# Gate weights at the end of the slot, statistics of new rows first, and column copies on ScalarE in the expert stage

**Profiler page.** The page is one execution under the profiler, slowest core; times in us unless marked ns, Lnnn a source line. Parts: engine busy times, 40 slices in busy tenths (PEclk is TensorE's granted clock), DMA queues, the critical chain, the costliest instruction groups (busy, mean ns, idle before and its releaser), DMA issues.

```text
span 1168.8 us, 36515 instructions
## 1 busy us (share of the span) xinstructions
PE 1073.1 (92%) x11605; PEld 888.2 (76%) x11605; DVE 909.4 (78%) x3685; ACT 665.1 (57%) x1721; POOL 500.5 (43%) x973
## 2 busy tenths in 40 slices
PE   4399999999999999999999999999982999999997
PEld 3277777777777777777777777777652999999997
DVE  6646888888888888888888888888864777777776
ACT  1136666666666666666666666666651555555554
POOL 2113444444444445444444534544442444444444
PEclk9569999999999999999999999999995999999999
DMA  8011222322322322321211211221003877777774
GB/s 259 25 42 47 75 71 86 123 84 86 124 85 84 125 84 84 123 74 57 85 57 57 84 59 57 78 65 37 19 26 91 229 225 221 220 203 223 225 217 115
DMA packets 69785, 126.55 MB, mean 108 GB/s; under 512 B 12122, under 2 KB 36357, under 8 KB 69600
## 3 DMA queue, kind: packets, MB, share of 16 engines
q1 hardware_dynamic: 40992, 71.30, 21.1%
q10 hardware_dynamic: 18400, 33.21, 10.2%
q0 software_dynamic: 10208, 19.71, 4.6%
HBM read 100.63 MB, written 25.10 MB: 108 GB/s over the span
## 4 chain that ended last, share of the span: by engine, by line
PE 42%; DVE 28%; issue 12%; POOL 8%; DVEq 6%; ACT 3%; DMA 1%; POOLq 0%; ACTq 0%; SPq 0%
PE ps L943 10%; PE ps L903 6%; PE ps L917 5%; DVEq L846 4%; PE ps L1005 4%; DVE patches L850 4%; PE ps L1069 4%; POOL rstd L393 4%; DVE patches L853 4%; DVE patches L859 3%; DVE kside L731 3%; ACT xn L469 3%; PE ps L983 2%; DVE stats L625 2%; PE ps L1064 2%
## 5 line engine op out<-in xcount | busy, mean ns | idle before, releaser
L787 DVE TENSOR_REDUCE rowmax<-ps 98x4 f32<-98x784 f32 x256 | 247.5, 967 | 82.8 <-PE ps L943 78.9
L536 ACT ACTIVATE room<-ps 98x784 f32<-98x784 f32 x256 | 210.7, 823 | 101.4 <-PE ps L950 94.6
L943 PE MATMUL ps<-kside,qside 18*98 18x196 f32 x2048 | 237.3, 350 | 2.3 <-DVE kside L652 1.4
L950 PE MATMUL ps<-qside,kside 18*98 18x196 f32 x2048 | 233.0, 345 | 0.3 <-ACT room L536 0.3
L558 ACT ACTIVATE room<-ps,room 128x128 f32<-128x128 f32 x500 | 142.8, 368 | 130.4 <-PE ps L1094 129.5
L389 POOL TENSOR_SCALAR shift<-mv 98x2 f32<-98x2 f32 x128 | 29.2, 228 | 385.5 <-DVE mv L630 380.6
L445 POOL DMA_INDIRECT h_out<-patches,room x125 | 121.5, 972 | 151.0 <-DVE patches L862 143.3
L943 PEld LDWEIGHTS ps<-kside,qside 18*98 18x98 f32 x2048 | 151.5, 162 | 41.1 <-issue 27.8
L903 PE MATMUL ps<-patches,wtok_s 128*128 128x196 f32 x768 | 158.0, 344 | 8.9 <-DMA ident<-consts_in 8.4
L415 POOL DMA_INDIRECT xsort<-room,pos_i x128 | 128.7, 1005 | 70.9 <-ACT room L469 42.3
L950 PEld LDWEIGHTS ps<-qside,kside 18*98 18x98 f32 x2048 | 149.1, 159 | 1.3 <-ACT room L536 1.0
(11 more groups left out here) (151 smaller groups left out, 1979.8 us busy)
## 6 DMA issues: line engine op xcount, KB each, us to landing
patches<-x_in SPq DMA_DIRECT2D x64, 588.0 KB, 4.0
room<-wexp_in ACTq DMA_DIRECT2D x125, 258.0 KB
room<-xsort SPq DMA_DIRECT2D x125, 130.0 KB, 3.4
w_s<-w_in SPq DMA_DIRECT2D x28, 256.0 KB, 4.4
b_s<-b_in SPq DMA_DIRECT2D x28, 128.0 KB, 4.6
xsort<-room,pos_i POOLq DMA_INDIRECT x128, 4.4
h_out<-patches,room POOLq DMA_INDIRECT x125
xsort<-filler SPq DMA_DIRECT2D x1, 1950.0 KB, 10.3
```

Source lines behind the costliest of these rows:

```text
L536: nc.scalar.activation(probs[:, h:h + 2].rearrange("p h c n -> p h (c n)"), ps[0:HALF, S2:S2 + 2, 0:2 * N], ACT.Exp, scale=float(HD) ** -0 ...
L787: v.tensor_reduce(rowmax[:, img.ring2].rearrange("p c h f -> p h c f")[:, 2 * p:2 * p + 2, :, ROW_MAX], ps[0:HALF, S1:S1 + 2, 0:2 * N].rea ...
L943: last_ = mm(ps[0:HALF, S1 + j, c * N:(c + 1) * N], qside[part, rows_.ring, g, half], kside[part, rows_.ring, g, :], start=True, stop=True)
L950: last_ = mm(ps[0:HALF, S2 + j, c * N:(c + 1) * N], kside[part, turned_.ring, g, half], qside[part, turned_.ring, g, :], start=True, stop= ...
```

**Old kernel.**

- time, median of 3 runs: 1166.63 us
- the profiled execution: time / span: 1170.78 us / 1168.8 us
- busy: TensorE / weight loads / VectorE / ScalarE / GpSimd: 92% / 76% / 78% / 57% / 43%
- mean granted TensorE clock: 0.963 of full speed
- stretch 500 to 780 us (images): TensorE / VectorE / ScalarE busy: 270.04 / 237.06 / 178.37 of 280 us
- stretch 900 to 1000 us (chunks): TensorE / weight loads / VectorE / ScalarE busy, DMA share: 98.41 / 94.16 / 70.85 / 53.90 of 100 us, 0.80
- line 558 (gelu, ScalarE), x500: 142.8 us busy, 368 ns each, 130.4 us idle before, 129.5 of it for TensorE line 1094

**Task.**

```python
h = patches(x) @ w.T + b                       # 768 -> 128 for each token
n = layernorm(h)
q, k, v = n @ q_w.T + q_b, n @ k_w.T + k_b, n @ v_w.T + v_b      # 8 heads of 16
scores = q @ k.T / sqrt(16) + col_bias         # col_bias from the edge list, one per key and head
h = h + softmax(scores) @ v @ o_w.T + o_b
f = layernorm(h)
gate = softmax(relu(f @ gw1 + gb1) @ gw2 + gb2)          # 8 experts
top_w, top_idx = top_k(gate, 2);  top_w = softmax(top_w)
out = sum over the two experts e of  top_w[e] * (gelu(f @ we1[e] + be1[e]) @ we2[e] + be2[e])
return h + out                                 # hidden width of an expert: 256
```

**Patch.** In the first stage the VectorE work of step 6 starts with the statistics of the new rows (i0). The gate arithmetic of image t-7 moves from step 5 to the end of step 7, interleaved with the computation of the row positions. Its sign comes from a comparison on VectorE, where GpSimd computed a difference before, and one multiplication is folded into a fused operation. The exponential of the gate's odds moves on ScalarE from step 7 to step 0 of the next slot, and the three VectorE operations behind it from step 0 to step 1. In the second stage the copy of the transposed columns from PSUM moves from VectorE to ScalarE, behind the four gelus; two waits are dropped from TensorE's program, and two others are merged into one ahead of the output layer.

The diff without its two hunks of declarations (the tile `later` and its semaphore go, `turned_rec` and `turned_ready` come):

```diff
@@ -415,12 +415,6 @@
                         pool.indirect_dma_start(
                             xsort, bass.IndirectOffsetOnAxis(ap=pos_i[:, i8.ring, c:c + 1], axis=0),
                             xs[:, i8.ring, c, :], None).then_inc(rows_sent[i8.ring], 16)
-                if i7.live:
-
-                    pool.wait_ge(top_f_ready, i7.n + 1)
-                    wait(pool, gate_d_ready, i7.n)
-                    nc.gpsimd.tensor_tensor(later[:], top_f[:, :, 1], top_f[:, :, 0], ALU.subtract).then_inc(
-                        later_ready, 1)
                 if i1.live:
 
                     pool.wait_ge(xn_ready, 2 * (i1.n + 1))
@@ -470,18 +464,18 @@
                                              sems[1], 1)
 
             def slot(t, it):
-                i0, i1, i2, i3, i4, i5, i6, i7 = (Image(t, it, lag, NB) for lag in range(8))
+                i0, i1, i2, i3, i4, i5, i6, i7, i8 = (Image(t, it, lag, NB) for lag in range(9))
                 for s in range(H):
                     if s == 3 and i7.live:
 
                         act.wait_ge(gate_d8_ready, i7.n + 1)
                         nc.scalar.activation(gate_e[:], gate_e[:], ACT.Exp).then_inc(gate_e_ready, 1)
-                    if s == 7 and i7.live:
-                        act.wait_ge(gate_d_ready, i7.n + 1)
-                        nc.scalar.activation(odds[:], gate_d[:], ACT.Exp, scale=2.0).then_inc(odds_ready, 1)
                     if s == 0 and i1.live:
                         wait(act, xncols_done, i1.n)
                         normed(i1, lambda c: xn[:, c], lambda c: tile_rows(i1.n)[:, c], rstd, shift, (shift_ready, xn_ready))
+                    if s == 0 and i8.live:
+                        act.wait_ge(gate_d_ready, i8.n + 1)
+                        nc.scalar.activation(odds[:], gate_d[:], ACT.Exp, scale=2.0).then_inc(odds_ready, 1)
                     if s == 7 and i4.live:
 
                         act.wait_ge(pv_done, 2 * (i4.n + 1))
@@ -550,6 +544,11 @@
                 act.dma_start(wring[:, ring], wexp[bass.ds(p, 1)].rearrange("o p w -> p (o w)")).then_inc(
                     w_loaded[ring], 16)
 
+            def turned(c):
+                act.wait_ge(xg_T, c + 1)
+                wait(act, hid_done, c - 2)
+                nc.scalar.activation(xg_cols[:, c % 3], ps[:, XBANKS[c % 2], 0:CH], ACT.Copy).then_inc(xg_ready, 1)
+
             def gelu(c):
                 r3, ring = c % 3, c % WR
                 wait(act, y_done, c - 2)
@@ -557,6 +556,8 @@
                 for j in range(4):
                     nc.scalar.activation(hid[:, r3, j], ps[:, HBANKS[r3], j * CH:(j + 1) * CH], ACT.Gelu,
                                          bias=wring[:, ring, 2 * HID + j:2 * HID + j + 1]).then_inc(hid_ready, 1)
+                if c + 2 < NCH:
+                    turned(c + 2)
                 if c + AHEAD < NCH:
                     load(c + AHEAD)
 
@@ -566,6 +567,8 @@
             act.wait_ge(pv_done, 2 * NB)
             for c in range(AHEAD):
                 load(c)
+            turned(0)
+            turned(1)
             chunks(gelu)
 
         @block.vector
@@ -672,15 +675,6 @@
                         dve.wait_ge(gate2_done, i7.n + 1)
                         v.tensor_tensor(logits[:, i7.ring], ps[0:HALF, PROJ, 2 * D:2 * D + 2 * NE].rearrange(
                             "p (c e) -> p c e", c=2), gb2_s[:], ALU.add).then_inc(logits_ready, 1)
-                    if s == 0 and i8.live:
-
-                        n, pair_w = i8.n, xs[:, i8.ring]
-                        dve.wait_ge(odds_ready, n + 1)
-                        v.tensor_scalar(odds1[:], odds[:], 1.0, None, ALU.add).then_inc(odds_step, 1)
-                        dve.wait_ge(odds_step, n + 1)
-                        v.reciprocal(pair_w[:, :, W_LO], odds1[:]).then_inc(w_ready, 1)
-                        dve.wait_ge(w_ready, 2 * n + 1)
-                        v.tensor_tensor(pair_w[:, :, W_HI], odds[:], pair_w[:, :, W_LO], ALU.mult).then_inc(w_ready, 1)
                     if s == 1 and i7.live:
 
                         dve.wait_ge(logits_ready, i7.n + 1)
@@ -692,6 +686,15 @@
                             v.max_index(top_i[:, c], top[:, i7.ring, c], logits[:, i7.ring, c]).then_inc(top_i_ready, 1)
                         v.tensor_tensor(gate_e[:], top[:, i7.ring], top[:, i7.ring, :, 0:1].to_broadcast([HALF, 2, NE]),
                                         ALU.subtract).then_inc(gate_d8_ready, 1)
+                    if s == 1 and i8.live:
+
+                        n, pair_w = i8.n, xs[:, i8.ring]
+                        dve.wait_ge(odds_ready, n + 1)
+                        v.tensor_scalar(odds1[:], odds[:], 1.0, None, ALU.add).then_inc(odds_step, 1)
+                        dve.wait_ge(odds_step, n + 1)
+                        v.reciprocal(pair_w[:, :, W_LO], odds1[:]).then_inc(w_ready, 1)
+                        dve.wait_ge(w_ready, 2 * n + 1)
+                        v.tensor_tensor(pair_w[:, :, W_HI], odds[:], pair_w[:, :, W_LO], ALU.mult).then_inc(w_ready, 1)
                     if s == 2 and i5.live:
 
                         dve.wait_ge(sums_T, i5.n + 1)
@@ -730,6 +733,11 @@
                         else:
                             v.tensor_tensor(kside[:, i1.ring].rearrange("p g n -> p (g n)"), ps[:, PROJ, 0:2 * N],
                                             k_add[:].rearrange("p g n -> p (g n)"), ALU.add).then_inc(k_ready, 2)
+                    if s == 6 and i0.live:
+                        dve.wait_ge(h_ready, i0.n + 1)
+                        norm_stats(tile_rows(i0.n), stats_ready, stats)
+                        wait(dve, shift_ready, i0.n)
+                        norm_aggr(i0, (stats_ready, mv_ready), stats, mv)
                     if s == 6 and i7.live:
 
                         n, r = i7.n, i7.ring
@@ -738,21 +746,6 @@
                         dve.wait_ge(base_ready, n + 1)
                         v.tensor_tensor(place[:, 0], ranks[0:HALF, 0], base[0:HALF, r, 0], ALU.add).then_inc(place_ready, 1)
                         v.tensor_tensor(base[:, r, 1], ranks[:, 2], base[:, r, 0], ALU.add).then_inc(base_mid, 1)
-                    if s == 5 and i7.live:
-
-                        n = i7.n
-                        dve.wait_ge(gate_e_ready, n + 1)
-                        v.tensor_reduce(gate_sum[:], gate_e[:], AX_X, ALU.add).then_inc(gate_step, 1)
-                        dve.wait_ge(later_ready, n + 1)
-                        v.tensor_scalar(sign[:], later[:], 0.0, 0.5, ALU.is_gt, ALU.subtract).then_inc(sign_ready, 1)
-                        dve.wait_ge(gate_step, 3 * n + 1)
-                        v.reciprocal(gate_rec[:], gate_sum[:]).then_inc(gate_step, 1)
-                        dve.wait_ge(gate_step, 3 * n + 2)
-                        dve.wait_ge(sign_ready, n + 1)
-                        v.tensor_tensor(gate_rec[:], gate_rec[:], sign[:], ALU.mult).then_inc(gate_step, 1)
-                        dve.wait_ge(gate_step, 3 * n + 3)
-                        v.scalar_tensor_tensor(gate_d[:], gate_e[:, :, 1], -1.0, gate_rec[:], ALU.add,
-                                               ALU.mult).then_inc(gate_d_ready, 1)
                     if s == 6 and i5.live:
                         dve.wait_ge(o_done, i5.n + 1)
                         dve.wait_ge(ob_added, i5.n + 1)
@@ -764,11 +757,6 @@
                         v.tensor_tensor(place[:, 1], ranks[0:HALF, 1], base[0:HALF, r, 1], ALU.add).then_inc(place_ready, 1)
                         v.tensor_tensor(base[:, (r + 1) % RING, 0], ranks[:, 3], base[:, r, 1],
                                         ALU.add).then_inc(base_ready, 1)
-                    if s == 6 and i0.live:
-                        dve.wait_ge(h_ready, i0.n + 1)
-                        norm_stats(tile_rows(i0.n), stats_ready, stats)
-                        wait(dve, shift_ready, i0.n)
-                        norm_aggr(i0, (stats_ready, mv_ready), stats, mv)
                     if s == 7 and i5.live:
                         dve.wait_ge(h2_ready, i5.n + 1)
                         norm_stats(xs[:, i5.ring, :, D:2 * D], stats2_ready, stats2)
@@ -789,12 +777,26 @@
                                             ps[0:HALF, S1:S1 + 2, 0:2 * N].rearrange("p b (c n) -> p b c n", c=2),
                                             AX_X, ALU.max).then_inc(max_ready, 1)
                     if s == 7 and i7.live:
-                        dve.wait_ge(pos_mid, i7.n + 1)
+
+                        n = i7.n
+                        dve.wait_ge(gate_e_ready, n + 1)
+                        v.tensor_reduce(gate_sum[:], gate_e[:], AX_X, ALU.add).then_inc(gate_step, 1)
+                        v.tensor_tensor(sign[:], top_f[:, :, 0], top_f[:, :, 1], ALU.is_lt).then_inc(sign_ready, 1)
+                        dve.wait_ge(gate_step, 2 * n + 1)
+                        v.reciprocal(gate_rec[:], gate_sum[:]).then_inc(gate_step, 1)
+                        dve.wait_ge(pos_mid, n + 1)
```

(28 more changed lines are left out.)

**Predicted.** TensorE was taken to set the pace of the image stage, with one stop per image, and to be nearly full in the expert stage. 1166.6 - 35 - 6 gave about 1125 us, range 1106 to 1148.

**Outcome.** The kernel now needs 3.3% less time.

| | before | after |
|---|---|---|
| time, median | 1168.82 us (1166.04 to 1184.02, 4 runs) | 1131.33 us (1124.29 to 1141.0, 4 runs) |
| ratio, 95% interval | | 0.9674 [0.963, 0.9718] |
| span of the profiled execution | 1168.8 us | 1127.9 us |
| one slot of the first stage, mean from the 7th to the 63rd transpose of normalised rows | 12.59 us | 12.11 us |
| last transpose of normalised rows starts at | 831.06 us | 802.59 us |

The kernel became 3.3% faster. The spans differ by 40.9 us: 28.5 us came in the first stage (831.06 minus 802.59), 12.4 us in the expert stage (256.94 minus 244.50), and nothing between the two (69.5 and 69.6 us). Two runs lie in a slower state (over 1.5% above the fastest of their kernel), which the ratios leave out: 1184.02 us before, and 1143.75 us with the statistics put back, further down.

What follows compares the result with a forecast made beforehand.

Steps and rivals of the forecast that it cites:

- 35 us from the first stage: First stage, TensorE's stop ahead of the transpose of normalised rows: 0.55 us of 0.73 regained for 63 images, 35 us.
- 6 us from the expert stage: Expert stage, copy of the columns moved from VectorE to ScalarE: 0.05 us for each of 125 chunks, 6 us.
- TensorE stops once an image because the statistics come late, and the stop will vanish: First stage: TensorE's transpose waits on the chain from VectorE's statistics, losing 0.44 to 0.73 us per image; the stop should vanish.
- The chain gains up to 1.7 us, more than the stop: First stage: statistics take the gate arithmetic's place, at 510.68 instead of 512.40, so the chain gains up to 1.7 us.
- The operation off GpSimd and the one off VectorE are worth nothing: First stage: one small VectorE operation and one on GpSimd go too, worth nothing on this path.
- In the expert stage VectorE's loop is the limit: Expert stage: VectorE never waits for TensorE; losing the copy returns some 0.2 us per chunk, but TensorE is nearly full.
- ScalarE might become the limit of that stage: Expert stage, strongest opposing case: ScalarE's work takes 2.4 us against 2.05 a chunk, loses 44 us, kernel ends at 1176 us.

**Why the prediction was right, and where its terms were off.**

The forecast was 1125 us (1106 to 1148), made of 35 us from the first stage and 6 us from the expert stage; the kernel took 1131.33 us against 1168.82. The main cause of the gain is that the statistics of the new rows on VectorE come earlier behind the key bias sum `kside`: they began 1.86 us behind its start before the change and begin 0.48 us behind it now. With that the chain of statistics, GpSimd's reciprocal root, ScalarE's normalisation and TensorE's transpose no longer ends last, and the slot fell from 12.59 us to TensorE's own 12.11 us, 28.5 us for the stage. The second cause is the copy of the columns, which left VectorE, 12.4 us. With the statistics back behind the ranks and the residual sum, the gate arithmetic back in step 5, and all else of the change kept, the slot was 12.59 us again and the kernel took 1151.37 us; with the copy alone put back on VectorE it took 1143.8 us, 12.5 us above the changed kernel.

The two terms add up to 41 us, and the profiled spans differ by 40.9 us (the medians by 37.5). That is luck in part, since two errors cancel: the first stage was put 6.5 us too high, the expert stage 6.4 us too low.

- **TensorE stops once an image because the statistics come late, and the stop will vanish.** Right. TensorE was busy for 270.04 of 280 us before and for 250.00 of 250 after, and its wait ahead of that transpose is gone.
- **0.55 us of the stop for each of 63 images, 35 us.** Too large; this is the mis-sized term. The slot lost 0.47 us, and 56 slots and the last one paid, not 63: the first six distances between transposes don't have the stop. The stage fell by 28.5 us. The forecast took its value between TensorE's recorded idle time, 0.44 us a slot, and the weight-load queue's, 0.73. The first was nearly right. The second overstates the loss: the queue is idle for 0.26 us ahead of that transpose with TensorE full, and 0.73 minus 0.26 is 0.47.
- **The chain gains up to 1.7 us, more than the stop.** Right in kind. The 1.7 us were read in a long slot, 12.9 us, of which there were four in 63; most took 12.56 us, and the statistics there came 1.38 us earlier. That is 0.9 us more than was needed, so either move was enough: with the statistics alone put back the slot was 12.12 us, with the gate arithmetic alone put back 12.12 us as well. The two moves don't add. The first takes the gain, the second gives margin (0.9 us in place of 0.2), which shows only in rare slots: two were 0.1 us long with either block put back.
- **The operation off GpSimd and the one off VectorE are worth nothing.** Right for GpSimd's: with the two VectorE blocks put back, but that operation still gone and the odds and weights still late, the slot was as before. That a small VectorE operation goes was a misreading: the gate arithmetic has five VectorE operations before and after, and the instruction count fell by 3685 - 3560 = 125, the copies of the chunks.
- **In the expert stage VectorE's loop is the limit, the copy gives it 0.2 us back, and 0.05 us of that shows, as TensorE is nearly full.** The limit is right, both sizes are off. VectorE's loop got 0.10 us shorter, not 0.2: it started its first b2 operation every 2.05 us at the median before and every 1.96 us after. The copy took 0.28 us, but part of it lay beside the reading of a register for the next chunk, and without it VectorE's idle time ahead of that operation grew from 0.37 to 0.47 us. All of the 0.10 us came through, 12.4 us over 124 chunks, because TensorE was not nearly full: it does a chunk in 1.89 us where nothing holds it up (in 10 of 124 chunks before the change, in 41 after), and its busy time of 98 in 100 us hid that, since its records overlap.
- **Fewer waits in TensorE's queue.** The forecast gave them no term. With TensorE's waits put back the kernel took 1128.97 us: none was due.
- **ScalarE might become the limit of that stage.** It didn't: with the copy it still waits for TensorE ahead of the gelus, 0.58 and 0.73 us in two chunks of the timeline, 83.4 us in all by the page, where it was 130.4.

**What to carry to other kernels.**

A stop on a full engine is worth its own length and not the length by which the chain to it is cut: here 1.38 us of relief gave 0.47 us a slot, and either of two moves would have given all of it. Take the length of such a stop from the mean period of the loop over many rounds, and from how much longer its weight-load queue idles there than elsewhere, not from one round. Count only the rounds that have the stop.

An instruction taken off the engine that sets the pace of a loop gives back only what of it stands in the chain: here 0.10 us of a copy of 0.28, since a register was being read beside it. And before trusting a busy share near 100% as "full", look for the shortest round of the loop: it was 1.89 us where the mean was 2.07.

**What the runs showed of the hardware.**

- **The spread of the runs goes with TensorE's granted clock.** After the change the runs took 1124.29, 1129.74, 1132.91 and 1141.0 us, at mean granted clocks of 0.960, 0.958, 0.954 and 0.947. One part of it can be seen. The trace of the kernel with TensorE's waits put back and that of the changed kernel differ in their first 80 us, where the two programs are the same. Stretches of the changed kernel (busy time of TensorE, weight loads, VectorE, ScalarE, GpSimd, then granted clock, DMA share, GB/s):

```profile
60.00:66.00 6.00, 6.00 (x24) 4.98 (x25) 2.29 (x3) 1.21 (x3) 1.92 (x5) 0.50 0.00 0
66.00:76.00 10.00, 10.00 (x51) 6.96 (x50) 3.78 (x9) 1.65 (x5) 0.24 (x1) 0.50 0.19 60
```

  and of the kernel with the waits put back:

```profile
60.00:66.00 6.00, 6.00 (x34) 4.72 (x32) 3.02 (x8) 1.23 (x4) 2.10 (x5) 0.71 0.00 0
66.00:76.00 10.00, 9.25 (x96) 7.04 (x96) 5.79 (x11) 4.59 (x10) 2.09 (x5) 1.00 0.19 61
```

  In the first the granted clock stays at 0.50 (1.2 GHz of the two levels) up to 76 us and is at 1.00 (2.4 GHz) from 79 us on, in the second it reaches 1.00 before 66 us. In 60 to 66 us TensorE's records cover all of the stretch in both. The second and third distances of transposes are 34.20 and 15.12 us in the first and 33.33 and 9.43 us in the second, 6.6 us in all. Of the seven traces five are like the first and two like the second. The rest of the spread, up to 1141.0 us, no trace shows. The Trainium skill, "TensorE: Matmul & The Clock Gate", section "What's actually happening", has the same two levels and says that the moment of the change isn't tied to the kernel's start and varies from run to run. The traces agree that it varies, but by some 15 us (between 63 and 64 us, and between 78 and 79 us), where the page has half a microsecond.
- **One operation on VectorE took three times as long beside one on GpSimd, and it cost the slot nothing.** The operation that builds `hot` on VectorE, two inputs from SBUF, took 664 ns at the median before and 217 ns after. Before, it ran 305.84 to 306.51 us while GpSimd's addition of the output bias, also from SBUF, ran 305.69 to 306.42; after, GpSimd reaches that addition later, when `hot` is done. With the statistics and the gate arithmetic both put back `hot` took 217 ns too, and the slot was 12.59 us: the 0.45 us went into VectorE's idle time ahead of the row maxima, which rose from 36.5 us before to 49.0 us in 300 to 750 us. The Trainium skill, "SBUF — State Buffer", section "SBUF: two separate sides", says that a VectorE operation with two SBUF inputs and a GpSimd operation that reads SBUF exclude each other for a whole instruction. These timings agree with it roughly: `hot` ends 0.09 us behind GpSimd's addition, less than the 0.22 us that it takes alone, so by the records the two overlap by 0.13 us; records of GpSimd are rough. No run moved this pair alone.
- **Some slots before the change were 0.34 us longer, and the margin hides the like.** In the slot of 12.89 us VectorE idled for 0.24 us ahead of the residual sum for no reason that the profile names. Such slots came every seven, from the 38th distance on (12.90, 12.89, 12.90 and 12.93 us), and again with the statistics and the gate arithmetic both put back. After the change no slot is long, but such pauses are still there ahead of the residual sum (line 753 now), seven slots apart:

```profile
582.08 0.42 DVE L753 TENSOR_TENSOR room<-ps,h_ring 98x256 f32<-98x256 f32 x1 [0.25 <-issue]
...
666.85 0.42 DVE L753 TENSOR_TENSOR room<-ps,h_ring 98x256 f32<-98x256 f32 x1 [0.24 <-issue]
```

  What the pause is was not tried.
